# Edge scatters and expert gathers of 128 rows instead of 125, and 16 more columns scattered

### What is the reference?

```python
edge_index = jnp.stack([src, dst])
x = x + _L0_gnn_ref(_layernorm(x), L0_gnn_W, L0_gnn_bias, src, dst, edge_weight)   # h[col]*val, summed by row
x = x + _L0_ffn_ref(_layernorm(x)[None], ...)[0]       # 8 experts, each token goes to its top 2
x = x + _L1_gnn_ref(_layernorm(x), edge_index, edge_weight, ...)   # three layers of the same sum, with batch norms
x = x + _L1_ffn_ref(_layernorm(x)[None], ...)[0]       # a shared expert, and the top 2 of 8 wider ones
```

### Which lines change?

Every scatter and every gather of results that had 125 rows gets 128.

- `pay_st`, `idx_st`, `slot_i`, `XN`, `rows` and `g` get 128 partitions. Rows 125 to 127 are padding. For a scatter they hold zeros, and indices of 48 rows added at the end of `pay_dram` (3 for each of the 16 staged columns); these are written once by GpSimd at the start (L556, L557 of the new code). For a gather they hold index 0 and the rows that arrive are not read.
- 192 columns are scattered (24 staging steps of 8 instead of 22) and 208 permuted; the passes take 80, 112 and 208 columns.
- SP waits for the constants before its first staging step. GpSimd clears `slot_i` at the start of each mixture, and VectorE waits for that (`s_pad`) before it writes the indices.

```diff
-SCATTERED = 176
+SCATTERED = 192
 SORTED = ((0, 80), (80, SCATTERED), (SCATTERED, EJ))
...
-        pay_st, idx_st = sb("pay_st", [P, 2, 8, 4]), sb("idx_st", [P, 2, 8], int32)
+        pay_st, idx_st = sb("pay_st", [128, 2, 8, 4]), sb("idx_st", [128, 2, 8], int32)
...
+                sp.wait_ge(s_const, 1)
                 for q, (start, end) in enumerate(SORTED[:-1]):
...
-                            sp.dma_start(pay_st[:, h, :, :], pay[:, cols, :]).then_inc(staged[h], 16)
-                            sp.dma_start(idx_st[:, h, :], slot_i[:, cols]).then_inc(staged[h], 16)
+                            sp.dma_start(pay_st[0:P, h, :, :], pay[:, cols, :]).then_inc(staged[h], 16)
+                            sp.dma_start(idx_st[0:P, h, :], slot_i[:, cols]).then_inc(staged[h], 16)
...
+                step(g.memset(pay_st[:], 0.0))
+                step(g.iota(idx_st[:], [[24, 2], [3, 8]], base=128 * EDGE_PAD - P, channel_multiplier=1, **f))
                 pool.sem_inc(s_const, 1)
...
-        self.XN = sb("xn", [P, NT, D])
+        self.got_first = sb("xn", [128, NT, D])
+        self.XN = self.got_first[0:P]
...
+        g.memset(self.slot_i[:], 0).then_inc(self.s_pad, 1)
         pool.wait_ge(self.s_rows, 16 * (NT // U))
...
-                    g.indirect_dma_start((self.rows if c else self.XN)[:, j, :], None, pg.Y, bass.IndirectOffsetOnAxis(
+                    g.indirect_dma_start((self.got_second if c else self.got_first)[:, j, :], None, pg.Y, bass.IndirectOffsetOnAxis(
...
+        dve.wait_ge(self.s_pad, 1)
-        step(v.tensor_copy(self.slot_i[:], slot_f[:]))
+        step(v.tensor_copy(self.slot_i[0:P], slot_f[:]))
...
-        pg.pay_dram = nc.dram_tensor("payloads", [128 * EDGE_PAD, 4], fp32).ap()
+        pg.pay_dram = nc.dram_tensor("payloads", [128 * EDGE_PAD + 48, 4], fp32).ap()
```

More of the change, by code:

```diff
@@ L534, in _ @@
                 sp.dma_start(pg.slots[:].rearrange("p c f -> p (c f)"),
-                             pg.pay_dram.rearrange("(p c) f -> p (c f)", p=128)).then_inc(s_back, 16)
+                             pg.pay_dram[0:128 * EDGE_PAD, :].rearrange("(p c) f -> p (c f)", p=128)).then_inc(s_back, 16)
                 sp.wait_ge(s_back, 16)
@@ L1185, in __init__ @@
             self.hs = sb("hid_shared", [128, 2, FK, 2 * P])
-            self.g = at["g"][0:P].rearrange("p (r c d) -> p r c d", r=self.RG, c=TOP)
+            self.g = at["g"].rearrange("p (r c d) -> p r c d", r=self.RG, c=TOP)
             places, tiles = room[0:P, late:late + wide], room[0:P, late + wide:]
@@ L1189, in __init__ @@
             self.xnt = net.h
-            self.rows = room[0:P, 0:NT * D].rearrange("p (j d) -> p j d", j=NT)
+            self.got_second = room[:, 0:NT * D].rearrange("p (j d) -> p j d", j=NT)
+            self.rows = self.got_second[0:P]
             self.features = self.b2_sb[:].rearrange("p e d -> p (e d)")[:, 0:2 * KD * CH].rearrange(
@@ L1200, in __init__ @@
         self.oh, self.cum = sb("oh", [P, NX, self.COLS]), sb("cum", [P, NX, self.COLS])
-        self.slot_f, self.slot_i = sb("slot_f", [P, self.COLS]), sb("slot_i", [P, self.COLS], int32)
+        self.slot_f, self.slot_i = sb("slot_f", [P, self.COLS]), sb("slot_i", [128, self.COLS], int32)
         self.low_i, self.tile_i = sb("low_i", [P, self.COLS], int32), sb("tile_i", [P, self.COLS], int32)
@@ L1229, in __init__ @@
             sem(n) for n in ("first_added", "combined", "finished", "out_stored"))
-        self.s_tick = sem("tick")
+        self.s_tick, self.s_pad = sem("tick"), sem("slots_padded")
         if net:
@@ L1734, in vector @@
                 self.s_back[r].wait(dve, 32 * (n // self.RG + 1))
-                step(v.scalar_tensor_tensor(a, self.g[:, r, 0, :], self.gate[:, 0, j:j + 1], a, ALU.mult, ALU.add))
-                ins = v.scalar_tensor_tensor(a, self.g[:, r, 1, :], self.gate[:, 1, j:j + 1], a, ALU.mult, ALU.add)
+                step(v.scalar_tensor_tensor(a, self.g[0:P, r, 0, :], self.gate[:, 0, j:j + 1], a, ALU.mult, ALU.add))
+                ins = v.scalar_tensor_tensor(a, self.g[0:P, r, 1, :], self.gate[:, 1, j:j + 1], a, ALU.mult, ALU.add)
                 ins.then_inc(self.s_comb, 1)
@@ L1822, in route @@
         step(v.tensor_reduce(slot_f[:], cum[:].rearrange("p b j -> p j b"), AXIS.X, ALU.add))
-        step(v.tensor_copy(self.slot_i[:], slot_f[:]))
-        step(v.tensor_scalar(self.tile_i[:], self.slot_i[:], 7, None, ALU.arith_shift_right))
-        step(v.tensor_scalar(self.low_i[:], self.slot_i[:], SLOT - 1, None, ALU.bitwise_and))
+        dve.wait_ge(self.s_pad, 1)
+        step(v.tensor_copy(self.slot_i[0:P], slot_f[:]))
+        step(v.tensor_scalar(self.tile_i[:], self.slot_i[0:P], 7, None, ALU.arith_shift_right))
+        step(v.tensor_scalar(self.low_i[:], self.slot_i[0:P], SLOT - 1, None, ALU.bitwise_and))
         step(v.tensor_copy(self.tile_f[:], self.tile_i[:]))
```

### What did one profiled run look like?

The page is one execution under the profiler, slowest core; times in us unless marked ns, Lnnn a source line. Parts: engine busy times, 40 slices in busy tenths (PEclk is TensorE's granted clock), DMA queues, the critical chain, the costliest instruction groups (busy, mean ns, idle before and its releaser), DMA issues. The chain is left out here.

```text
span 3020.5 us, 52822 instructions
## 1 busy us (share of the span) xinstructions
PE 2364.6 (78%) x14132; PEld 2120.9 (70%) x14132; DVE 1352.8 (45%) x3781; ACT 949.6 (31%) x2780; POOL 1480.0 (49%) x1445
## 2 busy tenths in 40 slices
PE   1989957989868956777566777567775799999999
PEld 0789957888758734676546766357664599999988
DVE  6789976666453343444343443433443531111122
ACT  4268856888211232000030000210000433333332
POOL 1388867777103374777607777237775001111152
PEclk9999979999968978889788897788986799999999
DMA  2100013333136933333313333133333249999932
GB/s 77 39 4 4 3 32 100 104 105 105 25 96 218 336 105 91 105 104 104 91 42 106 104 104 106 34 98 104 104 105 83 52 149 324 325 330 325 317 87 63
DMA packets 250354, 363.13 MB, mean 120 GB/s; under 512 B 64105, under 2 KB 195654, under 8 KB 249854
## 3 DMA queue, kind: packets, MB, share of 16 engines
q0 software_dynamic: 73728, 163.66, 20.0%
q1 hardware_dynamic: 173260, 194.84, 19.8%
q10 hardware_dynamic: 3250, 3.20, 0.3%
HBM read 322.19 MB, written 38.64 MB: 119 GB/s over the span
## 5 line engine op out<-in xcount | busy, mean ns | idle before, releaser
L746 POOL DMA_INDIRECT z_or_messages<-h_rows,agg_idx x768 | 729.7, 950 | 349.2 <-issue 223.0
L777 PE MATMUL ps<-z_or_messages 128*128 128x125 f32 x3072 | 485.2, 323 | 275.8 <-DMA z_or_messages<-h_rows,agg_idx 235.1
L777 PEld LDWEIGHTS ps<-z_or_messages 128*128 128x128 f32 x3072 | 451.9, 232 | 314.3 <-issue 251.5
L1374 POOL DMA_INDIRECT moe_room<-h_rows,moe_inverse x112 | 105.8, 945 | 698.7 <-PE ps L1464 392.4
L804 DVE TENSOR_TENSOR h_features<-h_features,ps 128x250 f32 x384 | 159.3, 415 | 507.4 <-PE ps L777 452.1
L719 ACT CAST agg_idx<-slots 128x4 int32 x264 | 51.7, 196 | 1051.6 <-PE ps L777 555.4
L571 POOL DMA_INDIRECT payloads<-pay_st,idx_st x176 | 251.5, 1429 | 160.2 <-DMA idx_st<-slot_i 107.1
L746 POOL DMA_INDIRECT agg_room<-h_rows,agg_idx x256 | 248.9, 972 | 96.0 <-issue 71.4
L1632 ACT ACTIVATE moe_room<-ps,moe_b 128x128 f32<-128x128 f32 x560 | 162.6, 367 | 365.8 <-PE ps L1476 365.8
L1476 PE MATMUL ps<-moe_room 128*128 128x128 f32 x2240 | 272.9, 277 | 5.9 <-DVE moe_room L1683 2.9
L1476 PEld LDWEIGHTS ps<-moe_room 128*128 128x128 f32 x2240 | 260.3, 193 | 12.6 <-issue 6.1
(11 more groups left out here) (282 smaller groups left out, 3356.2 us busy)
## 6 DMA issues: line engine op xcount, KB each, us to landing
moe_room<-in_L_ffn_W1p_dram SPq DMA_DIRECT2D x56, 1024.0 KB, 6.7
moe_room<-in_L_ffn_W2p_dram SPq DMA_DIRECT2D x56, 1024.0 KB, 7.4
moe_room<-in_L_ffn_w_dram SPq DMA_DIRECT2D x112, 256.0 KB, 5.0
expert_out<-moe_room SPq DMA_DIRECT2D x112, 128.0 KB, 5.8
z_or_messages<-h_rows,agg_idx POOLq DMA_INDIRECT x768, 2.7
h_rows<-moe_xn SPq DMA_DIRECT2D x10, 625.0 KB
h_rows<-layer_rows SPq DMA_DIRECT2D x10, 625.0 KB
agg_room<-h_rows,agg_idx POOLq DMA_INDIRECT x256
```

The source lines that it names most:

```text
L746: self.pg.nc.gpsimd.indirect_dma_start(self.G[:, k, :], None, self.pg.H, bass.IndirectOffsetOnAxis(ap=self.idx[:, k:k + 1], axis=0)).then_ ...
L777: last = nc.tensor.matmul(out[:, c, :], self.G[:, k, c * 128:(c + 1) * 128], self.S[:, k, :], start=(u == 0), stop=(u == PAIR - 1))
```

### What were the times without the change?

| | us |
|---|---|
| time, median of 3 runs (lowest to highest) | 3022.79 (3021.59 to 3027.01) |
| the profiled execution | 3022.26 |
| its span, from the first to the last instruction | 3020.5 |
| `stage_prepare`, to the last merge (L465) | about 0 to 437 |
| return of the first mixture's results (L1384 and behind) | about 1066 to 1170 |
| return of the second mixture's results (L1393) | about 2890 to 2973 |

### Did it help?

The edit saved 1.1% of the run time.

The changed kernel takes 2991.18 us (median of 4 runs, 2989.15 to 2991.97) against 3023.06 (3021.59 to 3027.01) for the kernel before: a ratio of 0.989, 95% interval 0.9878 to 0.9903. Its profiled execution is 2990.68 us long, with a span of 2988.8.

The account below looks back on a forecast made before the run. The merge was taken as bound by the scatter path, 13.5 us behind the TensorE-bound permutation. Forecast: 3022.3 - 29.4 (merge) - 3.0 (first group of gathers) = 2990 us, 8-in-10 range 2985 to 3012.

Parts of the forecast that it names:

- The pace of the scatters: Beside the permutation in `stage_prepare`, a 128-row scatter with issue takes 1.32 us, range 1.25 to 1.40.
- The scatter path: In `stage_prepare`, the last scatter starts at 393.4 us and the table is back through DRAM at 401.2.
- these two blocks stay: In the sort passes, the first and seventh scatters stay held for 8.20 and 14.20 us; the 25th starts at 172.95.
- The permuted path: In `stage_prepare`, sixteen fewer columns save 17.4 us, less 1.5 us of VectorE loss: ready at 404, the later path.
- The 1.5 us for VectorE's loss: In the permutation, more scatters per column push VectorE back, taken as 1.5 us added to the permuted path.
- the passes keep their total length: In the sort, 16 columns only move from the third pass to the second, so the total length stays.
- The merge: In `stage_prepare`, the merge begins at 404 instead of 433, 29.4 us sooner, and all behind it moves along.
- The first group: At the first mixture's return, the first four blocks' gathers gain 3.0 us, bounds 2.1 to 3.3.
- the later groups and the second mixture give nothing: In both returns, ScalarE's chain swallows the later groups' gain and TensorE hides the second mixture's gathers: nothing gained.
- A pace of 1.40: Rival in the permutation: scatters stay the later path, table back at 413.5, total 2999; chance 0.27 for pace 1.34 to 1.53.
- The locked rhythm: Rival in the permutation: VectorE sets the scatters' pace, unchanged at 1.64, table back at 442.6, total 3028; chance 0.10.
- The rows don't matter: Rival on scatters: 16 more cost their full price, table back at 455, total 3041; chance 0.04.

Follow-up runs that it names:

- the run with the first group alone: Changed kernel, but only gathers of results for the first mixture's first four blocks have 128 rows, all later ones 125: 2991.17 us, ratio 0.9903.

### Why was the prediction right, point by point?

**The pace of the scatters: right.** The floor was put at 0.946 + 0.30 us and is 0.954 + 0.30; the pace in the permutation was put at 1.32 and is 1.31 (from the 25th scatter at 175.17 to the last at 394.08: 218.9 us for 167). The nearest row, a gather at 1.02 us, gave about the mean of the permutation (1.005 us), though the line's median, forecast at 1.02, is 0.962. The picture behind it, a floor and a steady delay, is not what the runs show, and that it gave the number is partly luck. The pace goes in steps that are simple fractions of a column of 1.093 us: five scatters in six columns with 128 rows and also with 112, whose shortest scatter is 17 ns cheaper (1.31 both); eight in ten with 126 rows (1.36); two in three with 125 and also with 115, 16 ns cheaper (1.64 both).

**The scatter path: right to 0.4 us, by errors that cancel.** The table was forecast at 401.2, and the merge that waits for it starts at 401.55. But the first block lasted 8.94 us instead of 8.20, only five scatters ran between the two blocks and not six, and the 25th scatter starts at 175.17, not at 172.95. The step "these two blocks stay" was wrong: the first block ends with VectorE's second pass, whose 50 instructions take 12.39 us with 112 columns where they took 11.55 with 96 (in the run with 208, where the pass has 128 columns, they take 13.21 and the block 9.76). The quicker pace (167 x 0.009 = 1.5 us), and 7.47 instead of 7.84 us from the last scatter to the merge, made up for nearly all of that. That the staging holds nothing up was right.

**The permuted path: too late by 4 us, so the order of the two paths was wrong.** Forecast 404, measured 399.9 (399.44 + 0.47). Two terms fail. The 1.5 us for VectorE's loss are not there: it lost 0.08 us a scatter in the mean, where I took 0.24 from a bound of 0.30, and TensorE covers that; from the first column to L417 the permutation became 16.96 us shorter, near the 17.4 of sixteen columns. And "the passes keep their total length" holds for VectorE alone, whose 100 instructions of the second and third pass take 29.77 us against 29.76 before; for TensorE's products behind them it is wrong, and the permutation started 2.8 us sooner. The third pass took 22.3 instead of 25.4 us and the second 16.9 instead of 15.8. The granted clock differs there, in the third pass from 133 to 141 us (before, then after, then the run with 208 columns):

```profile
133.00:141.00 8.00, 7.45 (x25) 6.84 (x26) 7.96 (x22) 0.00 (x0) 6.90 (x4) 0.61 0.07 2
```

```profile
133.00:141.00 8.00, 6.53 (x29) 6.40 (x30) 7.76 (x24) 0.00 (x0) 6.81 (x4) 0.79 0.02 1
```

```profile
133.00:141.00 8.00, 7.63 (x46) 6.80 (x47) 8.00 (x25) 0.00 (x0) 7.39 (x3) 1.00 0.01 1
```

The nine experiments with the very same passes as the changed kernel show 21.0 to 25.7 us for the third pass and 14.9 to 17.9 for the second. Together the two passes take 41.2 us before and 39.2 after; in eight of the nine they take 36.3 to 39.5, and 43.6 only with 127 rows, whose scatters are the longest. So the 2 us are of the size by which executions of the same passes differ, but all of those eight lie below the one trace of the kernel before. Whether the new cut of the passes gives a part of them was not tested.

**The merge: forecast 29.4 us sooner, measured 31.8.** The permuted path, forecast as the later one at 404, was ready at 399.9, so the scatter path, forecast at 401.2, sets the merge at 401.55, by 1.6 us. The 2.4 us more are the distance between the two.

**The first group: right.** Forecast 3.0 of bounds 2.1 to 3.3, measured 3.3. The eighth gather starts 8.77 us after the first (forecast 8.75), and the landing fell from 4.2 to 2.8, so the upper bound was the right one. That the later groups and the second mixture give nothing is shown by the run with the first group alone.

**What the sum left out.** Between the merge and the return 3.3 us are given back, in the first edge sum, before the mixture and in its two layers, whose code the change does not touch. The traces of the changed kernel and of the twelve experiments, with or without padded rows, show 336.9 to 339.5, 66.5 to 68.0 and 135.7 to 141.3 us for the three stretches; the profiled execution of before lies below or at the lower end of the first two. I take it for the spread between executions; which cause it has was not tested. The forecast of 2990 came out at 2990.7 in the profiled run because this and the 2.4 us of the merge nearly cancel, which is luck.

**The rivals.** A pace of 1.40 (2999) did not come, though the run with 126 rows shows how near it lay: there the pace is 1.36, the merge is 10 us later and the total 2999.94. The locked rhythm (3028) is refuted at its price by the pace of 1.31, but it had a part of the mechanism: a rhythm with VectorE sets the pace in steps, and with 128 rows it goes to a shorter step. "The rows don't matter" (3041, which includes the 3.0 us of the gathers; 3044 without them) describes the split alone: 3048 was measured, and it takes 125 rows to get it. That the price follows the count of rows itself, as a smooth law would have it, is true of 125 against 128 only: 115 rows cost what 125 do, and 112 what 128 do.

The Trainium skill's rule of an exclusive lock (SBUF — State Buffer, section "SBUF: two separate sides"), that the loser waits for the whole instruction, is not seen here in that form. In the passes, scatters are held for 8.94 and 14.91 us, but over a run of some forty VectorE instructions that start 0.35 us apart in the third pass, and they end 0.8 to 1.1 us after it; so the prediction's 14.20 us agree with the rule only loosely, and what holds a scatter over so many instructions stays open. In the permutation, delays of 0.05 and 0.17 us beside VectorE instructions of 0.29 to 0.52 are all that shows.

### What carries over to other kernels?

Give an indirect DMA a count of rows that 16 divides, padding it with rows that are written to spare places or not read: 128 or 112 rows cost GpSimd 0.95 us here, 125 cost 1.17 and 127 cost 2.54. When one of two parallel paths becomes cheaper, move work onto it until both end together, and price the move with the new cost: the same split that gains 15 us at 128 rows (3006 to 2991) costs 26 us at 125 (3022 to 3048). A gain on a chain of groups is had only in the group whose wait still ends last; eight of a hundred gathers gave all of it that these runs can tell.

### What was not expected of the hardware?

- A scatter of 127 rows takes 2.54 us at the least and lands in 5.7 us, against 0.954 and 2.1 for 128 rows: the same kernel takes 3312.7 instead of 2991.2 us.
- TensorE can run the second pass of the sort wholly at its 1.2 GHz level or mostly at 2.4 GHz, in kernels that differ in little: 23.9 us with a pass of 96 columns in the run with 176 columns, 15.4 when that pass was cut at 112. In all fourteen traces the engine was busy for 4.00 of 4 us at a granted clock of 1.00 from 105 to 109 us, and idle for a third to a half of 113 to 117. Behind that the granted clock from 117 to 121 was 0.50 to 0.86 in thirteen of them, but 1.00 in the run with 126 rows, whose second pass is the shortest, 14.9 us, though the engine was as idle there (busy 2.44 of 4 us). What decides whether it falls and how soon it rises again stays open: the kernel before has a pass of 96 columns too, and there the clock was back at 0.96 from 125 us on.
- Scatters on GpSimd and the columns that VectorE prepares fall into step: with six counts of rows the pace in the permutation was five scatters in six columns, eight in ten, two in three or one in two, and a scatter 16 to 17 ns cheaper (115 against 125 rows, 112 against 128) did not change it.
